# A selective scan and a mixture of experts over shared tokens: ScalarE's softplus, four of sixteen input terms formed over tokens, expert silu read from PSUM, top two by keys, and a reordered schedule

### What does this kernel compute?

```python
# x: (2, 2048, 128); inner width 256, 16 states; 8 routed experts (top 2) and 2 shared ones, hidden 64
xn = _layernorm(x, axis=-1)

def _L0_attn_ref(x, W_in, b_in, W_x, b_x, W_dt, b_dt, W_out, b_out, A_log, D_param):
    x_proj, z = jnp.split(x @ W_in + b_in, 2, axis=-1)
    u = _silu(x_proj)
    A = -jnp.exp(A_log)
    Bm, Cm = jnp.split(u @ W_x + b_x, 2, axis=-1)
    dt = jax.nn.softplus(u @ W_dt + b_dt)
    def step(h, inp):                       # over the 2048 tokens of a batch
        u_t, dt_t, B_t, C_t = inp
        dA = jnp.exp(dt_t[..., None] * A)
        h = h * dA + (dt_t * u_t)[..., None] * B_t[:, None, :]
        y_t = jnp.einsum('bds,bs->bd', h, C_t) + D_param * u_t
        return (h, y_t)
    ...
    return (y * _silu(z)) @ W_out + b_out

def _L0_ffn_ref(x, ...):
    logits = xf @ router_w + router_b
    topk_vals, topk_idx = jax.lax.top_k(logits, 2)
    gates = softmax of the two chosen logits, zero elsewhere
    routed = silu(xf @ w1[e]) * (xf @ w3[e]) @ w2[e]
    return sum_e gates[e] * routed[e] + sum of the shared experts

x + _L0_attn_ref(xn, ...) + _L0_ffn_ref(xn, ...)
```

### What does the change do?

- dt comes from ScalarE's softplus function, once to SBUF and once into the PSUM bank, in place of absolute value, relu, exp, log and a VectorE sum. dt\*u moves from GpSimd to VectorE, which reads the bank.
- In every chunk but the last GpSimd forms 7 input terms (8 before), VectorE 5 (8 before), and 4 are formed "over tokens": TensorE transposes dt\*u and B, ScalarE multiplies (a column of B is now a scalar per partition), TensorE transposes the product back into `decay_ps`, and the decay of these states goes to an SBUF buffer of its own. In the last chunk it is 4, 9 and 3 (4, 12 and 0 before).
- The experts' silu reads PSUM directly, with no copies ahead of it, and all of it stands with the softplus in one block of ScalarE's list, with three table loads.
- The positions of the chosen experts come from comparisons and a second maximum over keys in place of `max_index`; GpSimd's casts and two of its three additions fall away.
- The residual is transposed and summed by TensorE into the output projection; ScalarE copies the result out in place of a VectorE addition.
- The first chunk has its own order and loads, and its gate ratio is a power on GpSimd. The last state of the last chunk is handled half by half.
- The schedule's slots are 16 times finer, and all engines' lists are reordered.

```diff
-POOL_B = [1, 3, 5, 7, 9, 11, 13, 15]
+POOL_B = [1, 3, 6, 8, 11, 13, 15]
+TOKEN_B = [4, 7, 10, 14]
 POOL_B_LAST = [1, 5, 9, 13]
+TOKEN_B_LAST = [3, 7, 11]
...
-C_RING, Y_RING, B_RING, BX_DVE_RING, BX_POOL_RING, H_RING = 4, 7, 2, 3, 2, 8
+C_RING, Y_RING, B_RING, BX_DVE_RING, BX_POOL_RING, BX_T_RING, H_RING = 4, 7, 2, 2, 2, 2, 8
...
+SCALAR = {"norm": 230, "xnt": 249, "ratio": 307, "silu_xz": 299, "save": 324, "part1": 340, "part2": 347, "part3":
+          349, "soft": 391, "skip": 469, "read_y": 790, "rows": 1014, "out": 1096, "b_t": 488, "u0": 441, "u1": 485}
...
+AT_STATE = {"load_b": -13, "load_c": 63, "spread_b": 273, "bx_pool": 349, "bx": 281, "bx_t": 200, "turn_bx": 315,
+            "decay0": 220, "decay1": 229, "scan0": 311, "scan1": 312, "keep": 295, "times_c": 406, "times_c_dve": 317,
+            "sum": 385}
...
@@ GpSimd
-                pool.tensor_copy(top_f[:], top_at[:, :, 0:2]).then_inc(s_diff, 1)
...
-                for q in range(PARTS):
-                    ins = pool.tensor_tensor(gates3[:, :, q], pick[:, :, 0], pick[:, :, 1], ALU.add)
-                ins.then_inc(s_gates, 1)
+                first, second = (pick[:, :, i].unsqueeze(2).to_broadcast([P, NT, PARTS, EXPERTS]) for i in range(2))
+                pool.tensor_tensor(gates3[:], first, second, ALU.add).then_inc(s_gates, 1)
...
-            def dt_times_u(n, k):
-                pool.wait_ge(s_dt, n * KD + k + 1)
-                pool.tensor_tensor(dtu[:, n % 2, k], dt[:, n % 2, k], xz[:, n % 2, k], ALU.mult).then_inc(s_dtu, 1)
...
@@ ScalarE
-            def expert_up(n, j):
-                if j == 0 and n >= 2:
-                    act.wait_ge(s_O, n - 1)
-                act.wait_ge(s_A, n * ET + j + 1)
-                nc.scalar.copy(hid[:, n % 2, j], job_psum(n, f"A{j}")[:]).then_inc(s_up, 1)
...
-            def softplus(n, k):
-                ps = job_psum(n, f"D{k}")
-                act.wait_ge(s_D, n * KD + k + 1)
-                nc.scalar.activation(soft[:, k], ps[:], ACT.Abs, bias=bias_dt[:, k:k + 1]).then_inc(s_act, 1)
-                nc.scalar.activation(ps[:], ps[:], ACT.Relu, bias=bias_dt[:, k:k + 1])
-                act.wait_ge(s_act, last_step())
-                nc.scalar.activation(soft[:, k], soft[:, k], ACT.Exp, scale=-1.0).then_inc(s_act, 1)
-                act.wait_ge(s_act, last_step())
-                nc.scalar.activation(soft[:, k], soft[:, k], ACT.Ln, bias=1.0).then_inc(s_soft, 1)
+            def softplus(n):
+                if n == 0:
+                    act.wait_ge(s_small, 16 * N_SMALL)
+                for k in range(KD):
+                    ps = job_psum(n, f"D{k}")
+                    act.wait_ge(s_D, n * KD + k + 1)
+                    nc.scalar.activation(dt[:, n % 2, k], ps[:], ACT.Softplus, bias=bias_dt[:, k:k + 1]
+                                         ).then_inc(s_dt, 1)
+                    nc.scalar.activation(ps[:], ps[:], ACT.Softplus, bias=bias_dt[:, k:k + 1]).then_inc(s_dtps, 1)
 
             def silu_up(n):
...
-                act.wait_ge(s_up, n * ET + ET)
-                nc.scalar.activation(hid[:, n % 2], hid[:, n % 2], ACT.Silu).then_inc(s_upsilu, 1)
-                nc.scalar.preload_act_table_set(EXP_LN_SET)
+                if n >= 2:
+                    act.wait_ge(s_O, n - 1)
+                for j in range(ET):
+                    act.wait_ge(s_A, n * ET + j + 1)
+                    nc.scalar.activation(hid[:, n % 2, j], job_psum(n, f"A{j}")[:], ACT.Silu).then_inc(s_up, 1)
...
+                if s in token_b(c):
+                    if TOKEN_N[c, s] >= 1:
+                        act.wait_ge(s_scan, KD * state(*BY_TOKEN[TOKEN_N[c, s] - 1]) + k + 1)
+                elif g > 0:
+                    act.wait_ge(s_scan, KD * (g - 1) + k + 1)
+                decay_s = decay_sb if s in token_b(c) else decay_ps
+                nc.scalar.activation(decay_s[:, k], dt[:, c % 2, k], ACT.Exp,
+                                     scale=a_neg[:, k, s:s + 1]).then_inc(s_decay, 1)
+
+            def keep_b_tokens(n):
+                act.wait_ge(s_BT, n + 1)
+                nc.scalar.copy(b_t[:, n % 2].rearrange("p t s -> p (t s)"), job_psum(n, "B0")[:, 0:NT * STATES]
+                               ).then_inc(s_bT, 1)
+
+            def keep_dtu_tokens(n, j):
+                if n >= 1 and j == 0:
+                    act.wait_ge(s_bxt, TOKEN_N[n, token_b(n)[0]])
+                act.wait_ge(s_U, 2 * n + j + 1)
+                nc.scalar.copy(dtu_t[:, 2 * j:2 * j + 2].rearrange("p t i -> p (t i)"), job_psum(n, f"U{j}")[:]
+                               ).then_inc(s_dtuT, 1)
+
+            def bx_tokens(c, s):
+                i = TOKEN_N[c, s]
+                act.wait_ge(s_bT, c + 1)
+                act.wait_ge(s_dtuT, 2 * (c + 1))
+                if i >= BX_T_RING:
+                    act.wait_ge(s_bxback, KD * (i - BX_T_RING + 1))
+                for t in range(NT):
+                    ins = nc.scalar.activation(bx_t[:, i % BX_T_RING, t], dtu_t[:, t], ACT.Copy,
+                                               scale=b_t[:, c % 2, t, s:s + 1])
+                ins.then_inc(s_bxt, 1)
...
+            def out_ready(c):
+                act.wait_ge(s_P, c + 1)
+                if c >= 1:
+                    act.wait_ge(s_sent, 16 * c)
+                nc.scalar.copy(out_sb[:].rearrange("p t d -> p (t d)"), job_psum(c, "P0")[:]).then_inc(s_out, 1)
...
+                    if (c := due("soft", turn, slot)) is not None:
+                        if c > 0:
+                            nc.scalar.preload_act_table(ACT.Silu)
+                            silu_up(c - 1)
+                        nc.scalar.preload_act_table(ACT.Softplus)
+                        softplus(c)
+                        nc.scalar.preload_act_table_set(EXP_LN_SET)
...
@@ VectorE
                 for t in range(NT):
-                    ins = V.max(top[:, t], logits[:, t])
...
+                    ins = V.max(top[:, t], by_token(n, 1)[:, t])
+                ins.then_inc(s_top, 1)
+                dve.wait_ge(s_top, n + 1)
+                for i in range(2):
+                    ins = V.tensor_tensor(by_token(n, 2 + i), by_token(n, 1),
+                                          top[:, :, i:i + 1].to_broadcast([P, NT, EXPERTS]), ALU.is_equal)
+                ins.then_inc(s_equal, 1)
+                dve.wait_ge(s_equal, n + 1)
+                V.scalar_tensor_tensor(second_key[:], by_token(n, 3), float(EXPERTS), every_tile(iota[:]),
+                                       ALU.mult, ALU.subtract).then_inc(s_second_key, 1)
+                dve.wait_ge(s_second_key, n + 1)
+                V.scalar_tensor_tensor(by_token(n, 4), by_token(n, 2), 2.0 * EXPERTS, second_key[:],
+                                       ALU.mult, ALU.add).then_inc(s_key, 1)
+                dve.wait_ge(s_key, n + 1)
                 V.memset(seat[:], 0.0)
                 for t in range(NT):
-                    ins = V.max_index(top_at[:, t], top[:, t], logits[:, t])
-                ins.then_inc(s_top, 1)
+                    ins = V.max(top_key[:, t], by_token(n, 4)[:, t])
+                ins.then_inc(s_topf, 1)
...
-            def softplus_sum(n, k):
-                dve.wait_ge(s_soft, n * KD + k + 1)
-                V.tensor_tensor(dt[:, n % 2, k], job_psum(n, f"D{k}")[:], soft[:, k], ALU.add).then_inc(s_dt, 1)
...
+            def dt_times_u(n, k):
+                dve.wait_ge(s_dtps, n * KD + k + 1)
+                V.tensor_tensor(dtu[:, n % 2, k], job_psum(n, f"D{k}")[:], u[:, k], ALU.mult
+                                ).then_inc(s_dtu, 1)
...
+                if s in token_b(c):
+                    bx_s, decay_s = decay_ps, decay_sb
+                    dve.wait_ge(s_bxback, KD * TOKEN_N[c, s] + d + 1)
...
-            def add_residual(c):
-                dve.wait_ge(s_P, c + 1)
-                dve.wait_ge(s_res, 16 * (c + 1))
-                if c >= 1:
-                    dve.wait_ge(s_sent, 16 * c)
-                V.tensor_tensor(out_sb[:], job_psum(c, "P0")[:].rearrange("p (t d) -> p t d", t=NT), x_res[:],
-                                ALU.add).then_inc(s_out, 1)
...
@@ TensorE
+                if kind == "U":
+                    pe.wait_ge(s_dtu, KD * (n + 1))
+                    for t in range(2):
+                        for k in range(KD):
+                            at = t * INNER + k * P
+                            ins = nc.tensor.transpose(ps[:, at:at + P],
+                                                      dtu[:, n % 2, k, (2 * j + t) * P:(2 * j + t + 1) * P], ident[:])
+                    ins.then_inc(s_U, 1)
...
+            def turn_bx(c, s):
+                i = TOKEN_N[c, s]
+                pe.wait_ge(s_bxt, i + 1)
+                for k in range(KD):
+                    pe.wait_ge(s_scan, KD * (state(c, s) - 1) + k + 1)
+                    for t in range(NT):
+                        ins = nc.tensor.transpose(decay_ps[:, k, t * P:(t + 1) * P],
```

(115 more changed lines are left out.)

432 lines of the change are left out of this document (213 added, 219 removed), and 10 rows, old and new, of tables (TENSOR, WHEN_FIRST, WHEN_LAST).

### What does the profiler show before the change?

How to read it: one execution, slowest core, us unless ns; L and a number is a source line. 1 busy time by engine, 2 the same in 40 slices (tenths; PEclk the granted TensorE clock), 3 DMA queues, 4 the chain that set the end, 5 groups by cost and what they waited for, 6 DMA issues and landing times.

```text
span 530.8 us, 6082 instructions
## 1 busy us (share of the span) xinstructions
PE 430.7 (81%) x1834; PEld 260.8 (49%) x1834; DVE 473.5 (89%) x640; ACT 372.3 (70%) x580; POOL 480.7 (91%) x302
## 2 busy tenths in 40 slices
PE   7674977659794789879796997878897698969995
PEld 3222644456462645546453754546454564635442
DVE  2168979997999979999999979999899999999993
ACT  3886598858887498856878488965978578763440
POOL 3467799999999999999999999999999999999860
PEclk9986897989999899968999599988999898998999
DMA  7132333443433432352325433344433533334230
GB/s 173 50 119 81 99 91 111 118 117 103 126 99 120 140 122 71 110 178 101 108 94 146 134 89 115 115 118 128 122 97 100 142 108 116 100 119 133 89 76 20
DMA packets 46750, 58.34 MB, mean 110 GB/s; under 512 B 8702, under 2 KB 22270, under 8 KB 46718
## 3 DMA queue, kind: packets, MB, share of 16 engines
q1 hardware_dynamic: 45918, 57.94, 36.0%
q10 hardware_dynamic: 704, 0.02, 0.1%
q0 software_dynamic: 96, 0.00, 0.0%
HBM read 55.33 MB, written 2.62 MB: 109 GB/s over the span
## 4 chain that ended last, share of the span: by engine, by line
DVE 41%; PE 29%; ACT 16%; issue 9%; POOL 3%; DMA 1%; DVEq 0%; POOLq 0%
DVE h_ring L801 26%; PE y_ps L1003 8%; DVE bx_dve L781 6%; ACT decay_ps L622 5%; PE job_ps L948 4%; PE y_ps L1031 4%; PE job_ps L907 3%; DVE hid L772 3%; POOL hc L480 2%; PE job_ps L965 2%; DVE hid L767 2%; DVE yz L823 2%; ACT hid L604 1%; ACT L684 1%; ACT soft L591 1%
## 5 line engine op out<-in xcount | busy, mean ns | idle before, releaser
L480 POOL TENSOR_TENSOR hc<-h_ring,c_sb 128x1024 f32<-128x1024 f32 x126 | 296.6, 2373 | 9.8 <-DVE h_ring L801 6.3
L622 ACT ACTIVATE decay_ps<-dt,a_neg 128x512 f32<-128x512 f32 x256 | 173.9, 688 | 116.0 <-DVE h_ring L801 114.5
L470 POOL TENSOR_TENSOR bx_pool<-dtu,b_sb 128x1024 f32<-128x1024 f32 x60 | 142.1, 2369 | 1.2 <-DVE h_ring L801 1.1
L801 DVE TENSOR_TENSOR_SCAN h_ring<-decay_ps,carry,bx_dve 128x512 f32<-128x512 f32 x104 | 127.1, 1264 | 9.2 <-ACT decay_ps L622 9.2
L1003 PEld LDWEIGHTS y_ps<-ident,hc 128*128 128x128 f32 x896 | 114.8, 153 | 35.4 <-issue 28.5
L1003 PE MATMUL y_ps<-ident,hc 128*128 128x128 f32 x896 | 124.8, 291 | 1.3 <-POOL hc L480 1.2
L801 DVE TENSOR_TENSOR_SCAN h_ring<-decay_ps,carry,bx_pool 128x512 f32<-128x512 f32 x88 | 107.4, 1261 | 0.2 <-POOL bx_pool L470 0.2
L781 DVE TENSOR_TENSOR bx_dve<-b_ps,dtu 128x1024 f32<-128x1024 f32 x68 | 81.5, 1199 | 6.0 <-PE b_ps L996 5.9
L965 PE MATMUL job_ps<-xn_t,w 128*128 128x512 f32 x80 | 44.9, 662 | 17.7 <-DVE hid L767 17.7
L907 PE MATMUL job_ps<-hid,w 128*128 128x512 f32 x80 | 41.4, 645 | 15.5 <-DVE dt L761 14.2
L801 DVE TENSOR_TENSOR_SCAN h_ring<-decay_ps,bx_dve 128x512 f32<-128x512 f32 x32 | 37.2, 1204 | 6.7 <-ACT decay_ps L622 6.7
(11 more groups left out here) (95 smaller groups left out, 552.1 us busy)
## 6 DMA issues: line engine op xcount, KB each, us to landing
c_sb<-bc_rows SPq DMA_DIRECT2D x128, 256.0 KB, 3.6
b_sb<-bc_rows SPq DMA_DIRECT2D x60, 256.0 KB, 3.3
x_t<-in_L_attn_x_dram SPq DMA_DIRECT2D x8, 256.0 KB, 3.9
x_res<-in_L_attn_x_dram SPq DMA_DIRECT2D x8, 256.0 KB, 4.6
out_dram<-out_sb SPq DMA_DIRECT2D x8, 256.0 KB, 4.9
w<-in_L_ffn_routed_w_dram SPq DMA_DIRECT2D x3, 256.0 KB, 2.9
bc_rows<-bc_sb SPq DMA_DIRECT2D x8, 64.0 KB, 1.6
w_in<-in_L_attn_W_in_dram SPq DMA_DIRECT2D x1, 256.0 KB, 3.4
```

The lines of the kernel that those rows point to most:

```text
L470: pool.tensor_tensor(bx_pool[:, i % BX_POOL_RING], dtu[:, c % 2], b_sb[:, i % B_RING].unsqueeze(1).to_broadcast([P, KD, CHUNK]), ALU.mult) ...
L480: pool.tensor_tensor(hc[:, g % Y_RING], h_ring[:, :, g % H_RING], c_sb[:, g % C_RING].unsqueeze(1).to_broadcast([P, KD, CHUNK]), ALU.mult) ...
L622: nc.scalar.activation(decay_ps[:, k], dt[:, c % 2, k], ACT.Exp, scale=a_neg[:, k, s:s + 1]).then_inc(s_decay, 1)
L801: V.tensor_tensor_scan(h_ring[:, d, g % H_RING], decay_ps[:, d], bx_s[:, d], carry[:, d, s:s + 1] if c % CPB else 0.0, ALU.mult, ALU.add). ...
```

### How long did it take before?

| | us |
|---|---|
| median of 3 executions | 533.6 (533.2 to 536.92) |
| the profiled execution | 532.55 |
| its span in the trace | 530.8 |

### What happened to the run time?

The kernel now needs 3.5% less time.

The changed kernel takes 514.97 us (median of 4, 514.73 to 517.02) against 533.4 us for the kernel before on the same chip. The ratio is 0.9652, with a 95% interval from 0.9601 to 0.9704: it is faster by 18.4 us. That lies inside the range of 487 to 521 and 13 us above the predicted 502.

The account below looks back on a forecast made before the run. The prediction took GpSimd to bound the seven like chunks, VectorE close behind: 533.6 us, less 41 of GpSimd work, less 6 at start and end, plus 15 of waiting, gives 502 us, range 487 to 521.

Parts of the forecast that it names:

- The main cause of the gain: In the seven like chunks: GpSimd sets the pace and loses 41 us of work in sum.
- close behind: In the like chunks: VectorE loses about 34 us in sum and is again second, a little below GpSimd.
- at equal cost: On VectorE: dt times u takes the place of the softplus sum and costs the same.
- The 15 us that were to be given back over all chunks: In the chunks: 1 to 3 us of waiting per chunk expected, 15 us in all lost from the gain.
- ScalarE's long block of silus, softpluses and table loads: In ScalarE's list: five silus, four softpluses and three table loads, about 9.7 us without a decay, the worst place.
- the way to "slower": ScalarE's block and TensorE's in-order waits idle VectorE 9 us more per chunk: 550 us; slower by over 1%, chance 0.07.
- The prediction's likeliest case: At ScalarE's block: the separate decay buffer lets VectorE scan two states (5 us) meanwhile; 502 us, faster by over 1%, 0.87.
- The step that failed: At the kernel's end, a chain of single steps after GpSimd stops: about 2 us shorter.
- The second mis-sized term: In chunk 0, counted among seven like chunks bounded by GpSimd: its share of GpSimd's 41 us relief.
- The start: Ahead of the first input term: fewer steps, about 4 us shorter.
- ScalarE's added work: In each like chunk: ScalarE gains some 7 us, to 53 to 54 us, under GpSimd's new 56 to 57.
- the sum was 533.6 - 41 - 6 + 15: Whole kernel: time before, less GpSimd's 41 us, less 6 for start and end, plus 15 of waiting: 502 us.

### Why was the prediction right, and where it was 13 us off?

**The main cause of the gain is the work taken off GpSimd, and it holds.** The prediction said that GpSimd sets the pace of the like chunks and loses 41 us of work. It lost 38.4 (480.7 to 442.3 us busy), and the six like chunks fell from 61.2 to 57.8 us each, 20.5 us in all, more than the whole gain of 18. With dt times u alone put back on GpSimd the kernel took 530.75 us in place of 514.97 and a like chunk 59.8: 15.8 us of the gain hang on that one move, although putting it back made VectorE's work less (53.0 us in a chunk, 54.2 before it was put back). TensorE's granted clock in the like chunks also rose, from 0.93 to 1.00; it was still 0.99 with dt times u put back, so it does not explain those 15.8 us, but its share in the rest of the gain was not separated.

**VectorE is close behind, as predicted, so the terms over tokens are needed as well.** It has 54.2 us of work in a chunk of 57.8, and waits for ScalarE on top. With the input terms over tokens undone and split 8 to 8 as before the kernel took 550.84 us, with GpSimd busy for 58.1 and VectorE for 57.5 us of a chunk of 61.9. One more term moved from GpSimd to VectorE gave 547.77 us, partly through a new wait of 3.6 us in TensorE's list. The parts do not add up one by one: putting back dt times u costs 15.8 us and the token terms 35.9, of a gain of 18.4. The other parts (the expert silu from PSUM, the routing by keys, the residual on TensorE, the new order) were not undone one at a time, and what each is worth is not shown.

**What the prediction did not see is why dt times u could move at all.** It wrote that dt times u replaces the softplus sum on VectorE "at equal cost". That is true (0.69 us against 0.67), but only because it reads dt from the PSUM bank. With dt read from SBUF the same product at the same place took 1.98 us on the mean and the kernel 532.87 us; with dt times u on VectorE from SBUF in the kernel before, that one became slower, 558.35 us. A VectorE product with both inputs in SBUF does not get through here until the running GpSimd product has ended: 15 of the 16 ended 0.55 us behind a GpSimd instruction (the other met none), and GpSimd's next then took 2.81 us in place of 2.36. The second write of the softplus, into the bank, costs ScalarE 0.65 us for each half of a chunk; without it the move's whole gain is gone. The Trainium skill, page "SBUF — State Buffer", section "Who interferes with whom", says that a VectorE instruction with two SBUF inputs contends with a GpSimd instruction that reads SBUF over one pair of ports that they share, under an exclusive lock. The traces agree: 1.98 us with both inputs in SBUF against 0.69 with one in PSUM.

The kernel before already showed it, in a product of only 64 elements per partition (timeline, 424 to 434 us):

```profile
426.96 2.36 POOL L480 TENSOR_TENSOR hc<-h_ring,c_sb 128x1024 f32<-128x1024 f32 x1
427.82 3.89 DVE L755 TENSOR_TENSOR pick<-iota,top_f 128x64 f32<-128x64 f32 x1
429.28 2.35 POOL L470 TENSOR_TENSOR bx_pool<-dtu,b_sb 128x1024 f32<-128x1024 f32 x1
```

It takes 0.2 us when it is free and 3.89 here, until the second GpSimd product is over. The change reads this one from PSUM too, where it takes 0.19 every time.

**The 15 us that were to be given back over all chunks: the size was fair, the owner was another.** GpSimd's idle time went from 0.4 to 2.0 us per like chunk, 9 us over six. The prediction had it as VectorE's wait for ScalarE's long block of silus, softpluses and table loads (9.7 us by its sum, 10.9 in the trace). That wait is there, 2.7 us per chunk, but GpSimd hardly stops for it; where GpSimd stops is the routing's subtraction, whose wait, mostly for VectorE's maxima, is 1.3 us a chunk. That this wait costs the kernel its full length was not tested. Taking the three table loads out of the block saved at most 2.0 us (512.97, within the noise), because ScalarE then waits for TensorE's products instead. The price of the block as the way to "slower" (9 us a chunk, 550 us) was far off. The prediction's likeliest case had the separate decay buffer cover the block, and that is not shown: with no token terms, and so without this buffer, VectorE waited 18.9 us from 120 to 420 us, against 19.2 in the kernel after.

**The step that failed is the end: predicted as 2 us shorter, it is 7.8 us longer** (1.3 in the last chunk, 6.5 behind the last scan). The expert work of a chunk now comes about half a chunk later: VectorE's first multiplication of it starts 7.5 us after the first scan of the last chunk before, and 37.3 us after it now. So the last chunk's own output products, all ahead of its last scan before, now stand behind the last sum, 4.3 us in TensorE's list. With the last chunk's experts cut to a quarter, and to one output product of five, the kernel after took 6.0 us less (508.98) and the kernel before 2.0 less (532.21), so by the medians 4 of the 7.8 us are this. By the traces it is nearly all: the last chunk and the end together fell from 78.5 to 69.1 us in the kernel after and from 70.7 to 68.8 in the kernel before, which leaves 0.3 us between them. The transposed residual (0.44 us) and the output transposes of the chunk before (0.44 us) stand in the same chain and are small. The prediction counted this work into the block of the next chunk's softpluses, and did not ask what the last chunk, which has no next, does.

**The second mis-sized term is chunk 0: about 5 us of relief were counted there, and none came** (60.4 to 60.6 us). Both reasons that follow are read from the traces and were not tested. In chunk 0 GpSimd was not the slowest: before the change it was busy for 50.1 of 60.4 us, where it was busy for 60.8 of 61.2 in a like chunk. And the new order puts a wait into this chunk. The timeline of the kernel after:

```profile
37.56 1.28 ACT L732 ACT_TABLE_LOAD   x1
38.85 1.27 ACT L580 ACTIVATE z<-job_ps,bias_in 128x512 f32<-128x512 f32 x2
40.17 3.72 PE L1041 MATMUL job_ps<-xn_t,w_in 128*128 128x512 f32 x4 [5.91 <-ACT z L580]
44.37 2.33 DVE L883 TENSOR_TENSOR_SCAN h_ring<-decay_sb,decay_ps 128x512 f32<-128x512 f32 x2 [5.14 <-PE decay_ps L1119]
47.23 1.28 ACT L739 ACT_TABLE_LOAD   x1
48.21 0.20 POOL L468 TENSOR_TENSOR diff<-top 128x4 f32<-128x4 f32 x1 [8.36 <-DVE top L804]
```

Two projections of chunk 0 are put off into ScalarE's block for the projections of chunk 1. TensorE waits 5.91 us until ScalarE frees a bank, the transposes for a token term stand behind that in its list, VectorE waits 5.14 us for them, and GpSimd 8.36. From the start of one table load to the start of the next this block is 9.7 us long here and 4.4 in a like chunk (330.64 to 335.03).

The start was well sized: 4 us shorter predicted, 5.4 measured. ScalarE's added work was put too high: some 7 us more per chunk predicted, 4.3 measured (46.2 to 50.5 us). So the sum was 533.6 - 41 - 6 + 15; measured, the six like chunks gave 20.5 us and the start 5.4, chunk 0 nothing, and the end took 7.8.

### What carries over to other kernels?

When work moves from GpSimd to VectorE, look first at where its operands lie: here, with one in PSUM it cost its own time, and with both in SBUF it cost the rest of the running GpSimd product and delayed the next. Count a relief only in the chunks where that engine is the slowest: price the first and the last chunk on their own, and ask of each step that a change puts off which chunk is left to do it at the end. When two engines are within a few us of each other, undo the parts one at a time and expect the losses to overlap, not to add (15.8 and 35.9 us here, of a gain of 18.4).

### What did the runs show of the hardware beyond that?

- A VectorE product of 128x512 with one PSUM input takes 0.68 us beside a running GpSimd product; with both inputs in SBUF it takes 0.69 at best, 1.98 on the mean and 2.71 at most, and GpSimd's following product grows from 2.36 to 2.81 us.
- ScalarE's softplus from a bank takes 0.69 us for 128x512, as its abs did (0.67), so two writes of it (0.69 and 0.65) replaced four functions of 0.62 to 0.67 us, at the price of its table load of 1.28 us.
- A scan with its decay in SBUF and its input in PSUM takes 1.26 us, the same as one with them the other way round (1.26), so the exchange of buffers for the token terms costs VectorE nothing.
